# Projections, taps and decays of a delta rule in a lane of their own, with one PSUM bank, in a six-block transformer kernel on one core

## The diff under test

A fifth lane e takes the norm, projections, taps, gates and decays of block 5 out of lane c, which starts at `c.natural`. Lane e has the third bank of c (`PC[:, 2]`) and passes the channel blocks through it in two halves; c keeps two banks, and its experts alternate between them. Buffers are laid out anew, so that e can work on the next tile beside c's experts. TURNS is a new order. For the first tile, ScalarE forms the three sums of absolute values, GpSimd rounds the second matrix after its rotation of the keys, VectorE rounds the other two, and the wait for the expert weights moves from the norm of block 5 to the routing. The semaphores of each norm's variance are merged into those of its statistics.

```diff
@@ -32,16 +32,16 @@
 
 
 TURNS = """
-b.p2_1 c.onorm_scale b.o1 a.at0_3 c.oT b.s4 b.p3 b.p3_1 b.o2 c.out a.av0 b.s5 b.p4 c.scale1 a.av0_T b.p4_1
-b.o3 a.av0_out c.norm6 b.s6 c.route c.route_probs b.p5 c.m0 b.p5_1 c.m1 c.m2 c.m3 c.m4 b.o4 c.m5 b.s7 b.p6
-c.m6 b.p6_1 b.o5 d.stats a.scale3 c.m7 c.gT0 b.p7 b.p7_1 b.o6 c.gT1 a.normf c.gT2 b.o7 c.down0 a.up0 a.up0_1
-b.oT_last c.down1 d.pool0 b.up0 b.up1 c.down2 a.up1 c.stats0 c.scale0 a.up1_1 a.up2 d.pool1 d.scale c.norm5
-a.up2_1 c.qkv0 c.qkv1 d.rep c.gba c.softplus a.down0 a.down1 a.down2 c.decay b.stats b.kl b.keysT0 b.keysT1
-b.kleftT c.conv_a c.decays b.scale0 b.mask c.conv_b c.silu a.norm_in a.keys0 b.normq c.natural b.qc a.scale1
-a.stats2 a.keys1 c.kqT c.dts c.unit b.q0 a.scale2 b.rope0 b.q1 b.rope1 b.q2 c.kqT_1 a.norm0 a.krope0 c.gram
-c.mask a.krope1 a.qk0 a.v0 c.lz0 b.rope2 a.s0_0 c.lt0 b.q3 b.rope3 b.qT0 c.lz1 b.qT1 a.s0_1 c.lt1 b.qT2
-a.krope2 c.lz2 b.qT3 a.krope3 a.at0_0 c.lt2 a.at0_1 b.s0 c.apply0 b.s1 a.krope b.p0 b.p0_1 b.s2 a.klrope
-c.apply1 a.s0_2 b.p1 b.p1_1 c.apply2 b.o0 c.apply3 a.s0_3 a.at0_2 c.onorm b.s3 b.p2
+a.down0 a.down1 d.scale e.softplus a.down2 b.stats b.kl c.gT2 e.decay b.keysT0 c.down0 b.keysT1 d.rep c.down1
+e.conv_a e.decays b.kleftT e.conv_b b.scale0 e.dts e.silu b.mask c.down2 a.norm_in a.keys0 b.normq c.natural
+b.qc c.kqT a.scale1 a.stats2 a.keys1 c.unit a.scale2 b.q0 b.rope0 b.q1 c.kqT_1 b.rope1 a.norm0 b.q2 a.krope0
+c.gram c.mask a.krope1 a.qk0 a.v0 c.lz0 a.s0_0 b.rope2 c.lt0 b.q3 b.rope3 b.qT0 c.lz1 b.qT1 a.s0_1 c.lt1
+a.krope2 a.krope3 b.qT2 b.qT3 a.at0_0 c.lz2 a.at0_1 b.s0 c.lt2 b.s1 b.p0 a.krope b.p0_1 a.klrope c.apply0 b.s2
+a.s0_2 b.p1 b.p1_1 a.s0_3 b.o0 c.apply1 b.s3 b.p2 b.p2_1 b.o1 c.apply2 b.s4 b.p3 c.apply3 b.p3_1 b.o2 a.at0_2
+c.onorm a.at0_3 b.s5 b.p4 b.p4_1 c.onorm_scale b.o3 c.oT b.s6 b.p5 b.p5_1 b.o4 c.out b.s7 a.av0 b.p6 c.scale1
+b.p6_1 c.norm6 b.o5 b.p7 b.p7_1 c.route c.route_probs c.m0 c.m1 a.av0_T b.o6 c.m2 b.o7 d.stats c.m3 d.pool0
+a.av0_out a.scale3 b.oT_last c.m4 b.up0 b.up1 a.normf e.stats c.m5 a.up0 e.scale c.m6 e.norm5 d.pool1 c.m7
+a.up0_1 e.qkv0 e.conv2 a.up1 e.conv1 e.conv0 a.up1_1 c.gT0 a.up2 c.gT1 a.up2_1 e.qkv1 e.gba
 """.split()
 
 
...
-FIRST = {"d": "d.stats", "a": "a.norm_in", "b": "b.stats", "c": "c.stats0"}
+FIRST = {"d": "d.stats", "a": "a.norm_in", "b": "b.stats", "e": "e.stats", "c": "c.natural"}
...
+            def ternary():
+
+                m = W13[:, 1].rearrange("p c n -> p (c n)")
+                above = W3m[:].rearrange("p c n -> p (c n)")[:, 0:DC * FFC * P]
+                below = WVO[:].rearrange("p h d -> p (h d)")[:, 0:DC * FFC * P]
+                pool.wait_ge(s["ld_f0"], 16 * 4)
+                pool.wait_ge(s["scaled"], 1)
+                pool.tensor_scalar(above, m, scales[:, 4:5], scales[:, 1:2], ALU.is_gt, MUL).then_inc(s["ternary_p"], 1)
+                pool.tensor_scalar(below, m, scales[:, 7:8], scales[:, 1:2], ALU.is_lt, MUL).then_inc(s["ternary_p"], 1)
+                pool.wait_ge(s["ternary_p"], 2)
+                pool.tensor_tensor(above, above, below, SUB).then_inc(s["ternary_p"], 1)
+                pool.wait_ge(s["ternary_p"], 3)
+                pool.tensor_tensor(above, above, m, SUB).then_inc(s["ternary_p"], 1)
+                pool.wait_ge(s["ternary_p"], 4)
+                pool.tensor_tensor(m, m, above, ADD).then_inc(s["ternary_p"], 1)
 
...
+                if t == 0:
+                    ternary()
                 yield "a.scale3"
                 rstd(t, "a", 2)
...
-            def lane_c(t):
-                yield "c.norm5"
+            def lane_e(t):
+                yield "e.norm5"
                 if t == 0:
                     pe.wait_ge(s["ld_s"], 16 * 5)
-                    pe.wait_ge(s["ld_m"], 16 * 4)
                 else:
-                    pe.wait_ge(s["residual_c"], nth(t - 1, 1, 2))
-                norm_T(t, "c", 0, 0, PC[:, 2])
+                    pe.wait_ge(s["pmp"], nth(t - 1))
+                norm_T(t, "e", 0, 0, PC[:, 2])
                 for part in range(2):
-                    yield f"c.qkv{part}"
+                    yield f"e.qkv{part}"
 
                     if part == 0:
-                        pe.wait_ge(s["lnT_c"], nth(t, 0, 2))
+                        pe.wait_ge(s["lnT_e"], nth(t))
+                    else:
+                        pe.wait_ge(s["conv"], nth(t, CK - 2, 2 * CK - 2))
                     for f in range(3 * part, min(3 * part + 3, QKVC)):
-                        last = chunks(PC[:, part, (f % 3) * P:(f % 3 + 1) * P],
-                                      lambda c: Wqkv[:, c, f * P:(f + 1) * P], lambda c: XNT["c"][:, c], DC)
+                        last = chunks(PC[:, 2, (f % 3) * P:(f % 3 + 1) * P],
+                                      lambda c: Wqkv[:, c, f * P:(f + 1) * P], lambda c: XNT["e"][:, c], DC)
                     last.then_inc(s["cv_ps"], 1)
-                yield "c.gba"
-                chunks(PC[:, 2, 0:SV + 2 * SH], lambda c: XNT["c"][:, c], lambda c: Wgba[:, c],
+                yield "e.gba"
+                chunks(PC[:, 2, D:D + SV + 2 * SH], lambda c: XNT["e"][:, c], lambda c: Wgba[:, c],
                        DC).then_inc(s["gb_ps"], 1)
-                yield "c.decays"
+                yield "e.decays"
 
                 pe.wait_ge(s["gl"], nth(t))
-                pe.wait_ge(s["g_tanh"], nth(t))
+                pe.wait_ge(s["conv"], nth(t, 2 * CK - 3, 2 * CK - 2))
                 mm(PC[:, 2, D:D + SH * S], const("later"), GL.rearrange("p h s -> p (h s)"),
                    start=True, stop=True).then_inc(s["dec_ps"], 1)
+
+            def lane_c(t):
                 yield "c.natural"
 
+                if t > 0:
+                    pe.wait_ge(s["residual_c"], nth(t - 1, 1, 2))
                 pe.wait_ge(s["cv_u"], nth(t))
...
-                    if e > 2:
-                        pe.wait_ge(s["m_g"], nth(t, e - 3, NE))
+                    if e > 1:
+                        pe.wait_ge(s["m_g"], nth(t, e - 2, NE))
                     for j, Wm in enumerate((W1m, W2m)):
-                        last = chunks(PC[:, e % 3, j * EH:(j + 1) * EH], lambda c: XNT["c"][:, c],
+                        last = chunks(PC[:, e % 2, j * EH:(j + 1) * EH], lambda c: XNT["c"][:, c],
                                       lambda c: Wm[:, c, e * EH:(e + 1) * EH], DC)
                     last.then_inc(s["m_ps"], 1)
                 for g in range(3):
                     yield f"c.gT{g}"
-                    pe.wait_ge(s["m_g"], nth(t, 5 + g, NE))
+                    if g < 2:
+                        pe.wait_ge(s["m_g"], nth(t, 6 + g, NE))
+                    else:
+                        pe.wait_ge(s["gT"], nth(t, 0, 3))
                     for f in range(4 * g, min(4 * g + 4, MHC)):
-                        last = tr(PC[:, (g + 2) % 3, (f % 4) * P:(f % 4 + 1) * P], MG[:, f * P:(f + 1) * P], ident)
+                        last = tr(PC[:, g % 2, (f % 4) * P:(f % 4 + 1) * P], MG[:, f * P:(f + 1) * P], ident)
                     last.then_inc(s["gT_ps"], 1)
                 for c in range(MHC):
                     if c % 4 == 0:
                         yield f"c.down{c // 4}"
-                        pe.wait_ge(s["gT"], nth(t, c // 4, 3))
-                    last = mm(PC[:, 2, 0:D], GT[:, c], W3m[:, c], start=c == 0, stop=c == MHC - 1)
+                        pe.wait_ge(s["gT"], nth(t, max(c // 4, 1), 3))
+                    last = mm(PC[:, 1, 0:D], GT[:, c], W3m[:, c], start=c == 0, stop=c == MHC - 1)
                 last.then_inc(s["residual_ps_c"], 1)
 
...
+            def weight_sum(k):
+
+                m = (W13[:, 0].rearrange("p c n -> p (c n)"), W13[:, 1].rearrange("p c n -> p (c n)"),
+                     W2[:].rearrange("p c n -> p (c n)"))[k]
+                act.wait_ge(s["ld_f0"], 16 * 4)
+                act.wait_ge(s["prep_pool"], 1)
+                return act.activation((W1m, W2m, W3m)[k][:].rearrange("p c n -> p (c n)")[:, 0:DC * FFC * P], m, ACT.Abs,
+                                      accum_out=small[:, 1 + k:2 + k])
+
...
+                    if t == 0 and half == 0:
+                        weight_sum(0)
+                        weight_sum(1)
...
                 norm_T(t, "a", 0, PA[:, 1])
+                if t == 0:
+                    weight_sum(2).then_inc(s["prep_act"], 1)
...
+            def lane_e(t):
+                yield "e.norm5"
+                norm_T(t, "e", 0, PC[:, 2])
+
+                def conv_now(part):
                     act.wait_ge(s["cv_ps"], nth(t, part, 2))
                     for c in range(3 * part, min(3 * part + 3, QKVC)):
-                        last = act.activation(CY[:, c], PC[:, part, c % 3 * P:(c % 3 + 1) * P], ACT.Copy,
+                        last = act.activation(CY[:, c], PC[:, 2, c % 3 * P:(c % 3 + 1) * P], ACT.Copy,
                                               scale=convw[:, c, CK - 1:CK])
                     last.then_inc(s["cv_now"], 1)
-                yield "c.gba"
+
```

(184 more changed lines are left out.)

51 lines of the change are left out of this document (26 added, 25 removed).

## The program it belongs to

```
def ternary_quant(w):                      # for w1, w3 and w2 of the feed-forward block
    s = mean(abs(w))
    return w + (clip(round(w / s), -1, 1) * s - w)

# block 5, gated delta rule (6 heads of 32)
q, k, v = silu(causal_conv4(x @ Wq.T)), ...    # four taps per channel, then q, k to unit length
beta, g = sigmoid(x @ Wb.T), -exp(A_log) * softplus(x @ Wa.T + dt_bias)
for each position:
    S = S * exp(g);  u = beta * (v - k @ S);  S = S + outer(k, u);  o = q @ S / sqrt(32)
y = (rmsnorm(o) * o_norm_w * silu(x @ Wg.T)) @ Wo.T

# block 6, experts (8 of width 176, the best two of each position weigh in)
y = sum_e w[e] * ((silu(x @ W1[e].T) * (x @ W2[e].T)) @ W3[e].T)
```

## Where the time went without the edit

| | before |
|---|---|
| median of three runs | 1491.1 us |
| the profiled execution's own time | 1491.79 us |
| its span | 1490.0 us |
| busy TensorE matmul, weight load | 1377.3 us (92%), 1151.5 us (77%) |
| busy VectorE, ScalarE, GpSimd | 953.9 us (64%), 739.8 us (50%), 385.5 us (26%) |
| mean granted TensorE clock | 0.966 |

### Its profile

The page is one execution under the profiler, slowest core; times in us unless marked ns, Lnnn a source line. Parts: engine busy times, 40 slices in busy tenths (PEclk is TensorE's granted clock), DMA queues, the critical chain, the costliest instruction groups (busy, mean ns, idle before and its releaser), DMA issues.

```text
span 1490.0 us, 41484 instructions
## 1 busy us (share of the span) xinstructions
PE 1377.3 (92%) x16706; PEld 1151.5 (77%) x16706; DVE 953.9 (64%) x3696; ACT 739.8 (50%) x2134; POOL 385.5 (26%) x616
## 2 busy tenths in 40 slices
PE   4789999999999999999999999999999999997947
PEld 3567796978879797878979697887969788794836
DVE  5857666676666667766666766666666766654532
ACT  1265636546463645646463654646364564634421
POOL 2041405041230505033050504214050412303010
PEclk8699999999999999999999999999999999997957
DMA  9410000010000001010000001000000100000000
GB/s 283 158 55 1 31 8 31 2 37 2 14 26 8 31 2 37 2 37 3 8 31 8 31 2 37 3 8 31 9 31 1 37 2 5 3 4 2 1 5 4
DMA packets 29127, 38.44 MB, mean 26 GB/s; under 512 B 12927, under 2 KB 23081, under 8 KB 28937
## 3 DMA queue, kind: packets, MB, share of 16 engines
q1 hardware_dynamic: 28936, 35.80, 7.4%
HBM read 33.69 MB, written 2.10 MB: 24 GB/s over the span
## 4 chain that ended last, share of the span: by engine, by line
PE 77%; DVE 12%; ACT 6%; issue 4%; POOL 1%; DMA 0%; SPq 0%; POOLq 0%; DVEq 0%
PE psx L543 32%; PE psx L761 7%; PE psx L897 6%; PE psx L961 5%; PE psx L829 4%; PE psx L767 3%; PE psx L708 3%; PE psx L755 2%; PE psx L636 2%; ACT mask L1049 2%; PE psx L746 1%; PE psx L645 1%; PE psx L955 1%; DVE LC L1473 1%; PE psx L588 1%
## 5 line engine op out<-in xcount | busy, mean ns | idle before, releaser
L1070 ACT ACTIVATE LB<-LB,stat_b 128x257 f32<-128x257 f32 x256 | 128.5, 504 | 65.3 <-DVE stat_b L1377 64.4
L429 POOL TENSOR_TENSOR ve_c<-ve_c,mhalf 128x1 f32<-128x1 f32 x32 | 17.3, 541 | 529.3 <-DVE ve_c L1238 529.3
L761 PE MATMUL psx<-LB 128*128 128x257 f32 x512 | 137.6, 391 | 1.5 <-DVE XN_b L1394 0.7
L543 PE MATMUL psx<-KR,LB 128*128 128x64 f32 x1024 | 131.7, 272 | 2.9 <-DVE stat_b L1377 1.3
L543 PEld LDWEIGHTS psx<-KR,LB 128*128 128x128 f32 x1024 | 124.8, 191 | 7.7 <-DVE stat_b L1377 6.7
L1377 DVE CUSTOM_DVE_ANT_0 LB<-mask,psx 128x257 f32<-128x257 f32 x256 | 104.4, 421 | 36.2 <-PE psx L761 35.6
L897 PEld LDWEIGHTS psx<-LC 32*32 32x32 f32 x7680 | 85.6, 109 | 46.7 <-issue 28.5
L897 PE MATMUL psx<-LC 32*32 32x32 f32 x7680 | 103.9, 198 | 14.0 <-DVE LC L1510 6.7
L1029 ACT ACTIVATE LA<-psx 128x256 f32<-128x256 f32 x48 | 18.4, 384 | 177.6 <-PE psx L543 177.6
L761 PEld LDWEIGHTS psx<-LB 128*128 128x128 f32 x512 | 86.5, 189 | 19.3 <-issue 7.4
L543 PE MATMUL psx<-W1m,XNT_c 128*128 128x176 f32 x512 | 99.0, 316 | 0.0
(11 more groups left out here) (259 smaller groups left out, 3274.3 us busy)
## 6 DMA issues: line engine op xcount, KB each, us to landing
CT<-in_ctxT SPq DMA_DIRECT2D x32, 514.0 KB, 4.5
xin<-in_x SPq DMA_DIRECT2D x16, 128.0 KB, 2.1
LB<-in_W_o SPq DMA_DIRECT2D x1, 2048.0 KB, 10.6
out<-XC SPq DMA_DIRECT2D x16, 128.0 KB, 1.7
W1m<-in_W1T SPq DMA_DIRECT2D x1, 1408.0 KB, 6.8
W2m<-in_W2T SPq DMA_DIRECT2D x1, 1408.0 KB, 10.3
W3m<-in_W3T SPq DMA_DIRECT2D x1, 1408.0 KB, 13.8
segi<-in_itok SPq DMA_DIRECT2D x64, 0.5 KB, 3.6
```

The source lines that it names most:

```text
L543: last = mm(o, lhs(c), rhs(c), start=c == 0, stop=c == n - 1)
L761: mm(PB[:, q, 0:T], QT[:, b, (2 * pb + q) * P:(2 * pb + q + 1) * P], KT[:, b], start=True, stop=True).then_inc(s["s_ps"], 1)
L1070: act.activation(EX[k % 2][:, q], EX[k % 2][:, q], ACT.Exp, bias=stat["b"][:, m:m + 1], scale=-1.0, accum_out=stat["b"][:, m + 2:m + 3]).t ...
```

## Measured

The kernel needs nearly the same time, 0.44% more.

The kernel after took 1497.7 us (median of 7 runs, 1496.99 to 1501.68), beside 1491.34 us for the kernel before in the same runs: a ratio of 1.0044, 95% interval 1.0031 to 1.0056. It is slower by about 6.4 us. The profiled execution of after has a span of 1494.6 us, 4.6 us more than before.

What follows compares the result with a forecast made beforehand. The prediction took TensorE to bound the kernel, busy 933.0 of 960 us between 280 and 1240 us. It summed 12 + 4 + 6 = 22 us saved, so 1469 us, range 1455 to 1484.

Steps and rivals of the forecast that it cites:

- 12 us in the steady state: TensorE, 280 to 1240 us: the silu product's wait gone from 14 tiles, 18 us, less 6 us given back.
- 4 us at the start: First tile: the up-projection begins near 59.5 us instead of 63.79 us, a gain of 4 us.
- 6 us at the end: Last tile: about 10 us of the previous tile's expert part fill the projections' waits, less 3 us; 6 us.
- The step that failed: First tile: GpSimd, free at 34.8 us, rounds in an estimated 22.5 us; third norm released near 57.5 us.
- The sums of absolute values: First tile's preparation: VectorE gives up these sums, 5.07 us, as part of the small gain at the start.
- TensorE's wait for the product that ends the convolution's silu: Steady state: this wait, 1.26 us a tile, taken as gone from 14 tiles, 18 us.
- the 6 us that the prediction gave back: Steady state: experts on two banks wait for the last but one, second projection for the first's taps; 6 us lost.
- its own terms, 10 us less 3 us: End: about 10 us of expert work fills projection waits, less 3 us for serial halves and two banks.
- The strongest way to the other side: TensorE stands 2 us a tile more at banks, GpSimd's rounding takes 10 us longer: about 1498 us; slower 0.08.

## Afterwards

### Why the prediction was wrong

The prediction was 1469 us, 22 us faster, as the sum of 12 us in the steady state, 4 us at the start and 6 us at the end. Measured was 1497.7 us, 6.4 us slower than before.

The main cause is that VectorE and GpSimd held each other up while both worked on SBUF. It made the first tile leave lane a (blocks 1 to 3) 14.4 us later, which is more than the change gained in the rest of the span. With the one rounding put back from GpSimd to VectorE, and all else of the change kept, the kernel took 1484.0 us, 7 to 9 us faster than the kernel before. With five GpSimd passes of the same size added to that kernel, whose result nothing uses, it took 1500.3 us. With the rounding and the sums moved alone, in the old four lanes, it took 1507.5 us.

- The step that failed: the prediction took GpSimd's rounding as work beside VectorE's, with GpSimd's end as the only cost (near 57.5 us). GpSimd ended near that estimate, at 60.5 us. But VectorE's four passes over 1536 columns went from 6.5 us (36.85 to 43.36) to 20.4 us (36.80 to 57.19), and they stand on the first tile's chain, since the next maxima of the attention are behind them in VectorE's queue. TensorE waited 17.06 us for the exponentials there. The up-projection began at 73.3 us, not at 59.5 us, and the first tile was 14.4 us later than before, where 4 us earlier was forecast. That is a miss of about 18 us.
- The Trainium skill names this: "SBUF — State Buffer", section "Who interferes with whom", says that GpSimd shares VectorE's second pair of SBUF ports, and that an instruction of VectorE with two SBUF inputs, or one in a two-port mode, is held up by a GpSimd instruction that reads SBUF, and the other way round. The trace agrees for the roundings: passes of 1.0 and 1.8 us alone took 4.9 to 5.7 us beside GpSimd, and GpSimd's 3.5 us became 4.8 us.
- The 4 us at the start were also misread. The prediction set 59.5 us, for the whole up-projection, against 63.79 us, where before only its last 16 of 48 matmuls began; the others had begun at 57.60 us, and the whole ended at 65.84 us. Begun at 59.5 us with the 6.93 us that all 48 took in the kernel after, it would have ended near 66 us (an estimate). So the term was near nothing even with GpSimd on time.
- The sums of absolute values, moved to ScalarE, brought next to nothing either. Their 5.07 us stood on the chain of waits, but TensorE was busy with the first projections of the attention until 1.1 us before their end. With the sums on ScalarE and all roundings on VectorE, the first tile ended 0.9 us earlier than before in one kernel and 0.3 us later in another.
- The steady state: TensorE's wait for the product that ends the convolution's silu (1.26 us a tile) did go, as forecast. Of the 6 us that the prediction gave back for waits at the experts' two banks and at the second projection nothing showed: neither is in TensorE's list of waits there. But the new order put GpSimd's products for the triangular levels beside two products of VectorE with both inputs in SBUF, which went from 0.36 us each to 0.70 and 1.45 us, and TensorE now waited 1.1 us a tile for what follows them. The same cause again: with GpSimd's level products moved behind them (and the rounding on VectorE), the two were back at 0.35 us and the kernel took 1469.0 us, 14.9 us less than with the rounding alone put back.
- The rest of the steady state: two tiles took 170.10 us instead of 170.95, though TensorE's idle time in them fell from 4.67 to 2.91 us. Its busy time rose from 166.28 to 167.19 us with as many matmuls, 0.45 us a tile. What in the new order and banks lengthens the matmuls was not tried; that part stays open. Over 13 tiles the gain was 4.6 us, not 12 us (for 14 tiles). One of these 13 periods took 87.9 us, where its neighbours took 85.05 us; TensorE's granted clock was 0.83 from 680 to 700 us in it.
- The end was sized about right: from the last tile's leaving lane a to the end of the span, 5.1 us less, with 6 us forecast (its own terms, 10 us less 3 us, give 7 us). The 1415.69 us that the prediction named is the addition ahead of the last tile's norm; the projections began at 1418.95 us. In the kernel after they started 9.4 us earlier, counted from the last tile's leaving lane a, as the experts of the tile before filled their waits.
- The strongest way to the other side was named with 1498 us, close to the measured time, but by other causes: 10 us from GpSimd's own length, where it was 3 us longer, and 2 us a tile of waits at banks, which did not come. That match is luck.

The kernel with the rounding back on VectorE and the level products moved took 1469.0 us, the forecast time, and that is partly chance too. Set against the trace before, its first tile ended 0.3 us later (4 us earlier was forecast), the next two tiles took 1.1 us more, 13 tiles took 18.8 us less (12 us was forecast for 14), and the end took 7.3 us less (6 us).

### What to carry to other kernels

Work that goes from VectorE to GpSimd is not free for VectorE when both then read SBUF: before moving it, look at what VectorE runs in that time, and price its passes over SBUF as if the two engines took turns. A busier VectorE with fewer instructions, or a line whose mean is several times that of lines of the same shape, shows it in the profile; so does a line whose instances differ, as the two 0.36 us products that took 0.64 and 1.44 us in the last two tiles of the kernel before. A queue order that shifts GpSimd by a fraction of a microsecond is enough to bring it about: there, GpSimd's level products began 0.16 us ahead of VectorE's two, and in the other tiles 0.5 us after the first of them. A wait that disappears from the list is worth what the period of a tile loses, and not its own length.

### What the runs showed of the hardware

How much VectorE loses beside GpSimd varied.

- VectorE's passes of 1536 columns were held almost until GpSimd's pass had ended (ends 0.3 to 1.6 us after it).
- The silu product of the kernel before, 640 columns with two SBUF inputs, ran from 488.86 to 490.00 us inside GpSimd's mask pass of 488.29 to 492.00 us and took 1.14 us, against 0.83 us in 15 tiles of after, where it ran without that pass. So a GpSimd instruction did not always hold VectorE to its end. It was so in 15 of the 16 tiles of the kernel before, so an estimated 0.3 us of the 1.26 us wait that the change removed came from GpSimd as well (1.14 less 0.83).
- Beside GpSimd's products of 64 columns (the keys' rotation), VectorE's two products of 192 columns kept their 0.36 us in the kernel before, and GpSimd's took 0.44 us instead of 0.32 us. What decides which engine loses, and how much, was not tried.
- VectorE's instructions that read one input from PSUM were not held up. Its additions of 128x128 took 0.28 us in the kernel before, in the 30 cases inside a GpSimd addition of two SBUF operands (L500) and in the 32 without GpSimd beside them. Its masked products (128x96) took 0.41 us a pair in both kernels, beside GpSimd's level products too.
